# Quantised feed-forward tiles: narrow scalar work moved from GpSimd to VectorE, the scatter, the result and the down products moved in the queues

## The chip, the cores and the metric

The kernel runs on one core of one Trainium2 chip. The metric is device time in microseconds of one execution, the median of several. The engines are TensorE (PE), VectorE (DVE), ScalarE (ACT), GpSimd (POOL) and SyncE (SP, which here only issues DMAs). Each engine takes its instructions strictly in the order of its own queue; between engines they wait on semaphores.

## The reference

2048 rows (4 x 512) of width D = 512 go through two stages, each with a residual. The first is a routed expert layer, the second a feed-forward layer with 8-bit rows and ternary weights:

```python
x = x + xattn(layernorm(x), token_ids, ctx, ctx, ctx)   # one of 4 experts per row, by token id
x = x + ffn(layernorm(x), w_gate, w_up, w_down, ln_weight)

def activation_quant(x):                                # per row
    s = 127 / clip(max|x|, 1e-5)
    return clip(round(x * s), -128, 127) / s
def weight_quant(w):                                    # per matrix
    s = 1 / clip(mean|w|, 1e-5)
    return clip(round(w * s), -1, 1) / s
def bit_linear(x, w): return activation_quant(x) @ weight_quant(w).T
def ffn(x):                                             # F = 2048
    h = silu(bit_linear(x, w_gate)) * bit_linear(x, w_up)
    h = ln_weight * h * rsqrt(mean(h * h) + 1e-6)
    return bit_linear(h, w_down)
```

## The kernel before

**First half (to about 165 us of the span).** Rows are gathered in the order of their experts, in NS = 19 slots of 128 rows, and go through the expert layer; beside it the three weight matrices are loaded, rounded to -1, 0, 1 and transposed. The change touches this part only where the first two tiles of the second stage are prepared.

**Second half.** The 16 tiles (NT) of 128 rows go through the feed-forward layer. The hidden width 2048 is cut into NC = 4 chunks of 512. All engines run the same loop, `step(u, par)`, each in an order of its own that is written out by hand; `live(u)` says whether tile u exists, and `par` is the parity of u, which picks one of two buffers. A step works on several tiles at once. What follows names the pieces, with the line of their instruction.

*Preparation of tile u+2.* VectorE: `tile_stats` (L1210), `tile_mean` (mean and variance, L1217), `tile_var` (L1223 negates the mean into column 5 of `sx`, semaphore `b_neg`; L1224 adds epsilon to the variance, `b_ve`), `tile_max` (largest of the centred row, L1231, `b_max`), `tile_inv` (reciprocal, L1235), `tile_factor` (factor of the rounding, L1241, `b_f`), and `tile_qx` one step later (the cast of the rounded rows, L1249, behind which SyncE transposes them by DMA). ScalarE: `tile_xc` centres the row (L651), `tile_xi` rounds it (L658). GpSimd: `x_scalars` (variance to the power -1/2, L483, `b_r`, and a multiple of it, L485) and `x_steps` (steps of the row for gate and up, L493 and L496, `b_gu`).

*Chunks of tile u.* TensorE `gate_up` (L893, 4 + 4 products), ScalarE `silu` (L666, for chunk 0 behind `b_gu`), VectorE `hidden(u, c)` (silu times up, L1259, `hb_ok`), GpSimd `weigh(u, c)` (times the weights of the norm, L504, `hw_ok`), ScalarE `square` for two chunks at a time (sum of squares, L677, `sq_ok`), VectorE `hidden_max` for two chunks at a time (L1266). The silu, the square and the chunk of one step stand behind one another in ScalarE's order: silu 2, `tile_xc`, silu 3, `square(u, 0)`, then in the next step `square(u, 1)`, silu 0.

*Rounding of tile u-1.* GpSimd `h_scalars` (L511 sum, L513 root, `p_r`, L515 a multiple, `p_rk`) and `h_steps` (the step of the hidden row: L522, L524, L528). VectorE `hidden_both` (L1275), `hidden_inv` (L1280), `hidden_factor` (L1287, waits for `p_rk`). ScalarE `tile_qi` rounds all 2048 (L686). VectorE `hidden_q` casts them (L1295). SyncE `tile_qT` transposes them by DMA.

*Down products and output of older tiles.* TensorE `down(u, part)` (L908, a quarter of 16 products), VectorE `result` (product times step plus residual, L1303, `res_ok`), GpSimd `scatter` (a copy of the indices, L534, and the indirect DMA to the output, L537).

The orders of one step, where the change touches them:

- GpSimd: `h_scalars(u-1)`, weigh 0, weigh 1, `h_steps(u-1)`, weigh 2, `x_scalars(u+2)`, `x_steps(u+1)`, weigh 3, `scatter(u-3)`. `h_steps(u-1)` waits for `res_ok` of tile u-3, whose column of `sh` it writes over.
- VectorE: chunk 0, stats, `hidden_max(u-1, 1)`, mean, `tile_qx(u+1)`, `hidden_both`, `tile_var`, `hidden_inv`, `hidden_factor`, chunk 1, `result(u-3)`, `hidden_q(u-1)`, chunk 2, `tile_max`, `tile_inv`, chunk 3, `hidden_max(u, 0)`, `tile_factor(u+2)`.
- TensorE: chunk 0, last quarter of down of tile u-3, then chunks 1, 2, 3, behind each of them the next quarter of down of tile u-2. In step 17, ahead of the last tile's down products, 14 products whose output nobody reads (`KEEP_WARM`, L922).

## Time and profile before

| | |
|---|---|
| median of 3 runs | 358.94 us (357.74 to 359.38) |
| the profiled execution | 358.9 us, of which 357.2 us from the first to the last instruction (the span) |
| mean granted TensorE clock | 0.961 of full speed |
| busy, share of the span | PE 86%, DVE 72%, POOL 72%, ACT 56% |
| chain that ended last, by engine | POOL 40%, PE 29%, issue 12%, DVE 7% |
| first chunk of tile 0, last chunk of tile 15 (L1259) | 164.7 us, 335.6 us |

The busy shares are means over the whole span. "Chain that ended last" is followed back from the last instruction, at each step to what released it or to the instruction before it on its engine; "issue" is time in which an engine waited for nothing that the profile shows. A row of a timeline gives the start in us from the start of the span, the duration in us, the engine, the line and the operation, the tile written and the tiles read with their shapes, the count, and in brackets the idle time of the engine ahead of it and what ended it. A start can lie before the end of the row above: the write of one instruction overlaps the start of the next.

### The profile page before, as it was taken

How to read it: one execution, taken by the hardware profiler on the slowest of the kernel's cores; microseconds unless marked ns; L12 is line 12 of the kernel's file. 1: busy time of each engine (PE TensorE's matmuls, PEld its weight loads, DVE VectorE, ACT ScalarE, POOL GpSimd, SP SyncE). 2: the span in 40 equal slices, each digit the busy share in tenths (PEclk: the TensorE clock that was granted, in tenths of full speed). 3: DMA queues.
4: the chain of work that ended last, by engine and by line, in shares of the span. 5: the costliest groups of instructions: out<-in, count | busy, mean ns of one | idle time of the engine just before them, and what ended most of it. 6: DMA issues, size and time to landing. Idle time of an engine off the chain costs nothing.

```text
span 357.2 us, 5583 instructions
## 1 busy us (share of the span) xinstructions
PE 308.3 (86%) x1481; PEld 151.9 (43%) x1482; DVE 258.9 (72%) x579; ACT 201.1 (56%) x284; POOL 256.6 (72%) x340
## 2 busy tenths in 40 slices
PE   2628699999779999899679998999989999999693
PEld 2514465555445555454224443444434444444241
DVE  6875748566777787669978878878788787877630
ACT  3643367455532572624486666867668766677520
POOL 2263888875675785084777798999888988989851
PEclk9856899999999999999999999999999999999987
DMA  6782256765557378606553143342363432434351
GB/s 228 252 301 71 89 177 204 253 211 131 121 147 212 112 156 199 177 17 112 109 105 63 27 103 89 76 103 62 86 100 64 103 82 69 103 82 82 90 133 44
DMA packets 77710, 44.15 MB, mean 124 GB/s; under 512 B 68144, under 2 KB 68144, under 8 KB 77552
## 3 DMA queue, kind: packets, MB, share of 16 engines
q1 hardware_dynamic: 70320, 23.08, 30.1%
q10 hardware_dynamic: 4560, 11.54, 9.8%
q0 software_dynamic: 2800, 9.18, 7.9%
q8 instruction: 13, 0.21, 0.2%
q14 instruction: 17, 0.14, 0.1%
HBM read 22.81 MB, written 4.19 MB: 76 GB/s over the span
## 4 chain that ended last, share of the span: by engine, by line
POOL 40%; PE 29%; issue 12%; DVE 7%; DMA 2%; ACT 2%; POOLq 1%; DVEq 1%; ACTq 0%
PE psum L827 21%; POOL STAGE L504 18%; POOL out_dram L537 4%; POOL xn L468 3%; POOL sh L522 3%; PE psum L908 2%; POOL sh L513 2%; PE psum L818 2%; POOL sx L483 2%; PE psum L807 2%; DVE STAGE L1259 1%; DMA WT<-w_tern 1%; POOL sx L493 1%; DMA CT<-STAGE 1%; POOL sh L528 1%
## 5 line engine op out<-in xcount | busy, mean ns | idle before, releaser
L893 PE MATMUL psum<-WT,STAGE 128*128 128x512 bf16 x512 | 120.5, 379 | 5.1 <-DVE STAGE L1259 3.7
L504 POOL TENSOR_TENSOR STAGE<-STAGE 128x512 f32<-128x512 f32 x64 | 80.9, 1272 | 10.8 <-DVE STAGE L1259 10.8
L893 PEld LDWEIGHTS psum<-WT,STAGE 128*128 128x128 bf16 x512 | 49.5, 98 | 66.7 <-DVE STAGE L1259 5.7
L908 PE MATMUL psum<-WT,CT 128*128 128x512 bf16 x256 | 66.4, 387 | 10.3 <-DMA CT<-STAGE 10.3
L1259 DVE SCALAR_TENSOR_TENSOR STAGE<-psum,sx,STAGE 128x512 f32<-128x512 f32 x64 | 47.8, 749 | 14.2 <-ACT STAGE L666 13.6
L686 ACT ACTIVATE STAGE<-STAGE,sh 128x2048 int16<-128x2048 f32 (+1 forms) x17 | 32.2, 1901 | 45.0 <-DVE sh L1287 45.0
L827 PE MATMUL psum<-CT,hT 128*128 x228 | 52.3, 379 | 5.1 <-DVE hT L1110 5.1
L827 PE MATMUL psum<-CT,xT 128*128 x228 | 55.3, 395 | 0.2 <-issue 0.2
L666 ACT ACTIVATE STAGE<-psum,sx 128x512 f32<-128x512 f32 x64 | 43.1, 677 | 9.3 <-PE psum L893 5.2
L908 PEld LDWEIGHTS psum<-WT,CT 128*128 128x128 bf16 x256 | 24.4, 99 | 44.9 <-DMA CT<-STAGE 16.4
L1266 DVE TENSOR_REDUCE sh<-STAGE 128x1 f32<-128x1024 f32 x32 | 38.6, 1207 | 0.9 <-POOL STAGE L504 0.9
L468 POOL TENSOR_SCALAR xn<-X,mv,rx 128x512 f32<-128x512 f32 x16 | 36.7, 2293 | 1.7
L677 ACT ACTIVATE CT<-STAGE 128x1024 bf16<-128x1024 f32 x32 | 33.7, 1053 | 5.2 <-DVE STAGE L1259 5.1
L827 PEld LDWEIGHTS psum<-CT,hT 128*128 128x128 f16 x228 | 22.3, 98 | 28.6 <-issue 6.2
L827 PEld LDWEIGHTS psum<-CT,xT 128*128 128x128 f16 x228 | 23.0, 101 | 25.4 <-issue 4.4
L598 ACT ACTIVATE g_a<-psum,z_scale 128x512 f32<-128x512 f32 x19 | 13.1, 688 | 34.1 <-PE psum L827 34.1
L461 POOL TENSOR_TENSOR rx<-ve,half_neg 128x1 f32<-128x1 f32 x19 | 10.9, 571 | 28.9 <-DVE ve L1098 28.7
L1127 DVE SCALAR_TENSOR_TENSOR h_a<-psum,h_scale,g_a 128x512 f32<-128x512 f32 x19 | 14.2, 748 | 18.7 <-ACT g_a L598 18.7
L537 POOL DMA_INDIRECT out_dram<-CT,oidx x16 | 17.4, 1086 | 10.9 <-DVE CT L1303 6.7
L554 POOL TENSOR_SCALAR STAGE<-STAGE,wscale 128x2048 int32<-128x2048 f32 x12 | 23.5, 1967 | 1.1 <-DVE wscale L1349 1.1
L623 ACT ACTIVATE hT<-psum 128x512 f16<-128x512 f32 x19 | 11.3, 597 | 22.8 <-PE psum L818 22.8
L714 ACT ACTIVATE w_junk<-STAGE 128x2048 bf16<-128x2048 f32 x12 | 22.9, 1912 | 0.0
(155 smaller groups left out, 416.4 us busy)
## 6 DMA issues: line engine op xcount, KB each, us to landing
STAGE<-experts_dram SPq DMA_DIRECT2D x4, 1024.0 KB, 9.5
STAGE<-w_up_dram ACTq DMA_DIRECT2D x8, 512.0 KB, 4.0
STAGE<-w_down_dram ACTq DMA_DIRECT2D x8, 512.0 KB, 4.1
STAGE<-w_gate_dram SPq DMA_DIRECT2D x4, 512.0 KB, 6.7
STAGE<-w_gate_dram ACTq DMA_DIRECT2D x4, 512.0 KB, 3.7
STAGE<-ln_weight_dram ACTq DMA_DIRECT2D x1, 1024.0 KB, 4.6
CT<-STAGE SPq DMA_TRANSPOSE x17, 4.2
X<-x_dram,idx POOLq DMA_INDIRECT x16, 3.6
```

The costliest lines, as they stand in the source:

```text
L468: nc.gpsimd.tensor_scalar(xn[s % 2][:, :], x_rows(s), mv[:, s % 4, 0:1], col(rx, s % 4), ALU.subtract, ALU.mult).then_inc(xn_ok, 1)
L504: nc.gpsimd.tensor_tensor(hw[par][:, c * D:(c + 1) * D], h[:, c * D:(c + 1) * D], lnw[:, c * D:(c + 1) * D], ALU.mult).then_inc(hw_ok, 1)
L537: nc.gpsimd.indirect_dma_start(out, bass.IndirectOffsetOnAxis(ap=oidx[:, par:par + 1], axis=0), res[par], None).then_inc(out_ok[par], 16)
L554: nc.gpsimd.tensor_scalar(w_chunk(c).bitcast(I32), w_chunk(c), col(wscale, c // WN), 0.0, ALU.mult, ALU.add).then_inc(w_int, 1)
L666: nc.scalar.activation(g_b[n % RING], gate_ps[pair(n)], ACT.Silu, scale=sx[:, par, 6:7]).then_inc(gs_ok, 1)
L677: nc.scalar.activation(junk, h[:, half * F // 2:(half + 1) * F // 2], ACT.Square, accum_out=sh[:, par, half:half + 1]).then_inc(sq_ok, 1)
L686: nc.scalar.activation(qi[:, cols], hw[par][:, cols], ACT.Copy, scale=sh[:, par, 12:13]).then_inc(qi_ok, 1)
L827: last = nc.tensor.matmul(ps, rows[:, part * KC + k, :], CT[:, bass.ds(off + (cpart * KC + k) * D, D)], start=(n == 1), stop=(n == 3 * KC))
L893: last = nc.tensor.matmul(ps[pair(n)].rearrange("p (c i) -> p c i", i=P), qxT[par][:, k, :], block_w[:, k, :, :], start=(k == 0), stop=(k ...
L908: last = nc.tensor.matmul(d_ps[par].rearrange("p (c i) -> p c i", i=P), qT[par][:, k, :], rows_w[:, k, :, :], start=(k == 0), stop=(k == F ...
L1259: nc.vector.scalar_tensor_tensor(h[:, c * D:(c + 1) * D], up_ps[pair(n)], sx[:, par, 7:8], g_b[n % RING], ALU.mult, ALU.mult).then_inc(hb_ ...
L1266: nc.vector.tensor_reduce(sh[:, par, 5 + half:6 + half], hw[par][:, half * F // 2:(half + 1) * F // 2], AXX, ALU.max, apply_absolute_value ...
```

## The change

- GpSimd's `x_scalars` and `h_scalars` become `x_root` and `h_root`: the roots alone. The rows' steps (largest value times root, at least epsilon) are made by VectorE, in two new pieces: `tile_step`, between `tile_max` and `tile_inv`, semaphore `b_s`; and `hidden_step`, ahead of `hidden_inv`, semaphore `v_s`. The reciprocal is taken of the step, and the factor is reciprocal times root times 127. GpSimd's `x_steps` and `h_steps` keep one instruction each.
- `tile_var` no longer negates the mean. ScalarE's `tile_xc` computes mean minus row, and the sign goes into the constants for gate and up (`wq127`).
- The scatter moves from the end of GpSimd's step to behind its first weighing, one step later (`scatter(u-4)`).
- VectorE's `result(u-3)` moves from behind chunk 1 to behind chunk 2.
- The down products come one chunk later: quarters 2 and 3 of tile u-3 behind chunks 0 and 1, quarters 0 and 1 of tile u-2 behind chunks 2 and 3. The 14 products of step 17 move along, with another left operand.

The diff (declarations of semaphores left out):

```diff
--- before.py
+++ after.py
...
@@ -477,22 +475,18 @@
                 slot_xn(s)
                 gather(3 + s)
-            def x_scalars(u, par):
+            def x_root(u, par):
                 pool.wait_ge(b_ve, u + 1)
+                if past(u, 2):
+                    pool.wait_ge(b_f, u - 1)
                 nc.gpsimd.tensor_tensor(sx[:, par, 1:2], sx[:, par, 0:1], half_neg[:, :], ALU.pow).then_inc(b_r, 1)
-                pool.wait_ge(b_r, 2 * u + 1)
-                nc.gpsimd.tensor_scalar(sx[:, par, 2:3], sx[:, par, 1:2], QMAX / QUANT_EPS, 0.0,
-                                        ALU.mult, ALU.add).then_inc(b_r, 1)
             def x_steps(u, par):
-                pool.wait_ge(b_max, u + 1)
+                pool.wait_ge(b_s, u + 1)
                 if past(u, 2):
                     pool.wait_ge(hb_ok, NC * (u - 1))
-                nc.gpsimd.tensor_scalar(sx[:, par, 3:4], sx[:, par, 4:5], sx[:, par, 1:2], QUANT_EPS,
-                                        ALU.mult, ALU.max).then_inc(b_a, 1)
-                pool.wait_ge(b_a, u + 1)
                 nc.gpsimd.tensor_scalar(sx[:, par, 6:8], wq127[:, 0:2], sx[:, par, 3:4], None,
                                         ALU.mult).then_inc(b_gu, 1)
@@ -504,28 +498,24 @@
                 nc.gpsimd.tensor_tensor(hw[par][:, c * D:(c + 1) * D], h[:, c * D:(c + 1) * D],
                                         lnw[:, c * D:(c + 1) * D], ALU.mult).then_inc(hw_ok, 1)
-            def h_scalars(u, par):
+            def h_root(u, par):
                 s = sh[:, par, :]
                 pool.wait_ge(sq_ok, 2 * (u + 1))
                 nc.gpsimd.tensor_scalar(s[:, 2:3], s[:, 0:1], s[:, 1:2], F * RMS_EPS, ALU.add, ALU.add).then_inc(p_v, 1)
                 pool.wait_ge(p_v, u + 1)
+                if past(u, 2):
+                    pool.wait_ge(v_f, u - 1)
                 nc.gpsimd.tensor_tensor(s[:, 3:4], s[:, 2:3], half_neg[:, :], ALU.pow).then_inc(p_r, 1)
-                pool.wait_ge(p_r, u + 1)
-                nc.gpsimd.tensor_scalar(s[:, 4:5], s[:, 3:4], float(F) ** 0.5 * QMAX / QUANT_EPS, 0.0,
-                                        ALU.mult, ALU.add).then_inc(p_rk, 1)
             def h_steps(u, par):
                 s = sh[:, par, :]
-                pool.wait_ge(v_m, u + 1)
-                nc.gpsimd.tensor_scalar(s[:, 9:10], s[:, 7:8], s[:, 3:4], float(F) ** 0.5, ALU.mult, ALU.mult).then_inc(p_a, 1)
-                pool.wait_ge(p_a, 2 * u + 1)
-                nc.gpsimd.tensor_scalar(s[:, 10:11], s[:, 9:10], QUANT_EPS, 0.0, ALU.max, ALU.add).then_inc(p_a, 1)
-                pool.wait_ge(p_a, 2 * u + 2)
+                pool.wait_ge(v_s, u + 1)
                 if past(u, 2):
                     pool.wait_ge(res_ok, u - 1)
-                nc.gpsimd.tensor_scalar(s[:, 11:12], s[:, 10:11], wq127[:, 2:3], None, ALU.mult).then_inc(p_d, 1)
+                nc.gpsimd.tensor_scalar(s[:, 11:12], s[:, 9:10], wq127[:, 2:3], float(F) ** 0.5,
+                                        ALU.mult, ALU.mult).then_inc(p_d, 1)
             def scatter(u, par):
@@ -545,7 +535,7 @@
                     gather(s)
                 u = t - FIRST - 1
                 if u in (0, 1):
-                    x_scalars(u, u)
+                    x_root(u, u)
                 if u == 1:
                     x_steps(0, 0)
                 for c in QUANT.get(t, []):
@@ -557,24 +547,25 @@
             def step(u, par):
                 if live(u - 1):
-                    h_scalars(u - 1, 1 - par)
+                    h_root(u - 1, 1 - par)
                 if live(u):
                     weigh(u, par, 0)
+                if live(u - 4):
+                    scatter(u - 4, par)
+                if live(u):
                     weigh(u, par, 1)
                 if live(u - 1):
...
                     weigh(u, par, 2)
                 if live(u + 2):
-                    x_scalars(u + 2, par)
+                    x_root(u + 2, par)
                 if live(u + 1):
                     x_steps(u + 1, 1 - par)
                 if live(u):
                     weigh(u, par, 3)
-                if live(u - 3):
-                    scatter(u - 3, 1 - par)
-
-            for u in range(NT + 3):
+
+            for u in range(NT + 4):
                 step(u, u % 2)
@@ -644,11 +635,12 @@
             def tile_xc(u, par):
-                act.wait_ge(b_neg, u + 1)
+                act.wait_ge(b_mv, u + 1)
                 if past(u, 1):
                     act.wait_ge(b_xi, u)
-                nc.scalar.activation(xc, X1[:, u * D:(u + 1) * D], ACT.Identity, bias=sx[:, par, 5:6]).then_inc(b_xc, 1)
+                nc.scalar.activation(xc, X1[:, u * D:(u + 1) * D], ACT.Identity, scale=-1.0,
+                                     bias=mvb[:, par, 0:1]).then_inc(b_xc, 1)
             def tile_xi(u, par):
@@ -911,21 +903,19 @@
                     last.then_inc(d_ok, 1)
             def step(u, par):
-                if live(u):
-                    gate_up(u, par, 0)
-                if live(u - 3):
-                    down(u - 3, 1 - par, NC - 1)
-                if u == NT + 1:
-
-                    pe.wait_ge(hb_ok, NC * NT)
-                    for _ in range(KEEP_WARM):
-                        last = nc.tensor.matmul(y_ps[0], qT[1 - par][:, 0, :], WT[:, down0:down0 + D], start=True, stop=True)
-                    last.then_inc(kept_warm, 1)
-                for c in range(1, NC):
+                for c in range(NC):
                     if live(u):
                         gate_up(u, par, c)
-                    if live(u - 2):
-                        down(u - 2, par, c - 1)
+                    if c < 2 and live(u - 3):
+                        down(u - 3, 1 - par, c + 2)
+                    if u == NT + 1 and c == 2:
+
+                        pe.wait_ge(hb_ok, NC * NT)
+                        for _ in range(KEEP_WARM):
+                            last = nc.tensor.matmul(y_ps[0], WT[:, down0:down0 + P], WT[:, down0:down0 + D], start=True, stop=True)
+                        last.then_inc(kept_warm, 1)
+                    if c >= 2 and live(u - 2):
+                        down(u - 2, par, c - 2)
             for i in range(2):
@@ -1219,27 +1209,36 @@
             def tile_var(u, par):
                 dve.wait_ge(b_mv, u + 1)
                 if past(u, 2):
-                    dve.wait_ge(b_r, 2 * (u - 1))
-                nc.vector.tensor_scalar(sx[:, par, 5:6], mvb[:, par, 0:1], -1.0, None, ALU.mult).then_inc(b_neg, 1)
+                    dve.wait_ge(b_r, u - 1)
                 nc.vector.tensor_scalar(sx[:, par, 0:1], mvb[:, par, 1:2], LN_EPS, None, ALU.add).then_inc(b_ve, 1)
             def tile_max(u, par):
                 dve.wait_ge(b_xc, u + 1)
                 if past(u, 2):
-                    dve.wait_ge(b_a, u - 1)
+                    dve.wait_ge(b_s, u - 1)
                 nc.vector.tensor_reduce(sx[:, par, 4:5], xc, AXX, ALU.max, apply_absolute_value=True).then_inc(b_max, 1)
+            def tile_step(u, par):
+
+                dve.wait_ge(b_max, u + 1)
+                dve.wait_ge(b_r, u + 1)
+                if past(u, 2):
+                    dve.wait_ge(b_gu, u - 1)
+                nc.vector.tensor_scalar(sx[:, par, 3:4], sx[:, par, 4:5], sx[:, par, 1:2], QUANT_EPS,
+                                        ALU.mult, ALU.max).then_inc(b_s, 1)
+
             def tile_inv(u, par):
-                dve.wait_ge(b_max, u + 1)
-                nc.vector.reciprocal(sx[:, par, 8:9], sx[:, par, 4:5]).then_inc(b_inv, 1)
+                dve.wait_ge(b_s, u + 1)
+                nc.vector.reciprocal(sx[:, par, 8:9], sx[:, par, 3:4]).then_inc(b_inv, 1)
             def tile_factor(u, par):
                 dve.wait_ge(b_inv, u + 1)
-                dve.wait_ge(b_r, 2 * (u + 1))
-                nc.vector.tensor_scalar(sx[:, par, 9:10], sx[:, par, 8:9], QMAX, sx[:, par, 2:3],
-                                        ALU.mult, ALU.min).then_inc(b_f, 1)
+                if past(u, 2):
+                    dve.wait_ge(b_xi, u - 1)
+                nc.vector.tensor_scalar(sx[:, par, 9:10], sx[:, par, 8:9], sx[:, par, 1:2], QMAX,
+                                        ALU.mult, ALU.mult).then_inc(b_f, 1)
             def tile_qx(u, par):
                 dve.wait_ge(b_xi, u + 1)
@@ -1271,20 +1270,29 @@
                 dve.wait_ge(hm_ok, 2 * (u + 1))
                 if past(u, 2):
-                    dve.wait_ge(p_a, 2 * (u - 1))
+                    dve.wait_ge(v_s, u - 1)
                 nc.vector.tensor_tensor(s[:, 7:8], s[:, 5:6], s[:, 6:7], ALU.max).then_inc(v_m, 1)
+
+            def hidden_step(u, par):
+                s = sh[:, par, :]
+
+                dve.wait_ge(v_m, u + 1)
+                dve.wait_ge(p_r, u + 1)
+                if past(u, 2):
+                    dve.wait_ge(p_d, u - 1)
+                nc.vector.tensor_scalar(s[:, 9:10], s[:, 7:8], s[:, 3:4], QUANT_EPS / float(F) ** 0.5,
+                                        ALU.mult, ALU.max).then_inc(v_s, 1)
             def hidden_inv(u, par):
                 s = sh[:, par, :]
-                dve.wait_ge(v_m, u + 1)
-                nc.vector.reciprocal(s[:, 8:9], s[:, 7:8]).then_inc(v_i, 1)
+                dve.wait_ge(v_s, u + 1)
+                nc.vector.reciprocal(s[:, 8:9], s[:, 9:10]).then_inc(v_i, 1)
             def hidden_factor(u, par):
                 s = sh[:, par, :]
                 dve.wait_ge(v_i, u + 1)
-                dve.wait_ge(p_rk, u + 1)
-                nc.vector.tensor_scalar(s[:, 12:13], s[:, 8:9], QMAX, s[:, 4:5], ALU.mult, ALU.min).then_inc(v_f, 1)
+                nc.vector.tensor_scalar(s[:, 12:13], s[:, 8:9], s[:, 3:4], QMAX, ALU.mult, ALU.mult).then_inc(v_f, 1)
             def hidden_q(u, par):
                 for i, cols, _ in halves(u):
@@ -1345,9 +1353,10 @@
                     link(nc.vector.tensor_reduce(col(wmean, w), wtot_ps[:, 0:WN], AXX, ALU.add))
                     link(nc.vector.tensor_scalar(col(wmean, w), col(wmean, w), 1.0 / (D * F), QUANT_EPS,
                                                  ALU.mult, ALU.max))
-                    link(nc.vector.tensor_scalar(col(wq127, w), col(wmean, w), 1.0 / QMAX, None, ALU.mult))
+                    link(nc.vector.tensor_scalar(col(wq127, w), col(wmean, w), (-1.0 if w < 2 else 1.0) / QMAX, None, ALU.mult))
                     nc.vector.reciprocal(col(wscale, w), col(wmean, w)).then_inc(w_mean, 1)
                 if u - 1 in (0, 1):
+                    tile_step(u - 1, u - 1)
                     tile_inv(u - 1, u - 1)
                     tile_factor(u - 1, u - 1)
                 slot_hl(t)
@@ -1379,23 +1388,24 @@
                 if live(u + 2):
                     tile_var(u + 2, par)
                 if live(u - 1):
+                    hidden_step(u - 1, 1 - par)
                     hidden_inv(u - 1, 1 - par)
                     hidden_factor(u - 1, 1 - par)
...
                 if u == 0:
                     clamp(3 * WN - 2)
-                if live(u - 3):
-                    result(u - 3, 1 - par)
                 if live(u - 1):
                     hidden_q(u - 1, 1 - par)
...
                 if u == 0:
                     slot_add(NS - 1)
+                if live(u - 3):
+                    result(u - 3, 1 - par)
                 if live(u + 2):
                     tile_max(u + 2, par)
-                if live(u + 2):
+                    tile_step(u + 2, par)
                     tile_inv(u + 2, par)
                 if live(u):
                     hidden(u, par, 3)
```

## Rows read from the trace of the kernel before

**Rows 1.** Timeline of GpSimd, one tile of the steady loop.
```profile
243.61 0.31 POOL L511 TENSOR_SCALAR sh<-sh 128x1 f32<-128x1 f32 x1
...
244.78 0.19 POOL L515 TENSOR_SCALAR sh<-sh 128x1 f32<-128x1 f32 x1
244.94 2.50 POOL L504 TENSOR_TENSOR STAGE<-STAGE 128x512 f32<-128x512 f32 x2
247.54 0.65 POOL L522 TENSOR_SCALAR sh<-sh 128x1 f32<-128x1 f32 x1
...
248.60 0.31 POOL L528 TENSOR_SCALAR sh<-sh,wq 128x1 f32<-128x1 f32 x1
248.87 1.27 POOL L504 TENSOR_TENSOR STAGE<-STAGE 128x512 f32<-128x512 f32 x1
250.10 0.57 POOL L483 TENSOR_TENSOR sx<-sx,half_neg 128x1 f32<-128x1 f32 x1
...
251.44 0.31 POOL L496 TENSOR_SCALAR sx<-wq,sx 128x2 f32<-128x2 f32 x1
```

**Rows 2.** Timeline of VectorE, the same tile.
```profile
241.53 0.75 DVE L1259 SCALAR_TENSOR_TENSOR STAGE<-psum,sx,STAGE 128x512 f32<-128x512 f32 x1 [0.98 <-ACT STAGE L666]
...
244.00 0.26 DVE L1249 CAST STAGE<-STAGE 128x512 bf16<-128x512 int16 x1
...
244.37 0.15 DVE L1280 RECIPROCAL sh<-sh 128x1 f32<-128x1 f32 x1
...
245.08 0.21 DVE L1287 TENSOR_SCALAR sh<-sh 128x1 f32<-128x1 f32 x1 [0.56 <-POOL sh L515]
245.28 0.75 DVE L1259 SCALAR_TENSOR_TENSOR STAGE<-psum,sx,STAGE 128x512 f32<-128x512 f32 x1
245.95 0.74 DVE L1303 SCALAR_TENSOR_TENSOR CT<-psum,sh,X 128x512 f32<-128x512 f32 x1
247.37 0.69 DVE L1295 CAST STAGE<-STAGE 128x2048 bf16<-128x2048 int16 x1 [0.67 <-ACT STAGE L686]
247.97 0.75 DVE L1259 SCALAR_TENSOR_TENSOR STAGE<-psum,sx,STAGE 128x512 f32<-128x512 f32 x1
...
249.35 0.16 DVE L1235 RECIPROCAL sx<-sx 128x1 f32<-128x1 f32 x1
249.53 0.75 DVE L1259 SCALAR_TENSOR_TENSOR STAGE<-psum,sx,STAGE 128x512 f32<-128x512 f32 x1
```

**Rows 3.** Timeline of VectorE, first chunks of steps 1, 3, 14 and 15.
```profile
176.26 0.75 DVE L1259 SCALAR_TENSOR_TENSOR STAGE<-psum,sx,STAGE 128x512 f32<-128x512 f32 x1
...
197.65 0.75 DVE L1259 SCALAR_TENSOR_TENSOR STAGE<-psum,sx,STAGE 128x512 f32<-128x512 f32 x1 [0.99 <-ACT STAGE L666]
...
318.40 0.75 DVE L1259 SCALAR_TENSOR_TENSOR STAGE<-psum,sx,STAGE 128x512 f32<-128x512 f32 x1 [0.99 <-ACT STAGE L666]
...
328.31 0.75 DVE L1259 SCALAR_TENSOR_TENSOR STAGE<-psum,sx,STAGE 128x512 f32<-128x512 f32 x1 [1.07 <-ACT STAGE L666]
```

**Rows 4.** Windows: stretch; length, busy us of PE, PEld, DVE, ACT, POOL; clock, DMA.
```profile
176.00:187.00 11.00, 7.67 (x34) 3.11 (x35) 8.48 (x20) 6.96 (x11) 8.48 (x14) 1.00 0.59 108
241.53:307.41 65.88, 62.87 (x289) 27.75 (x289) 52.31 (x115) 46.96 (x67) 59.21 (x97) 1.00 0.41 85
```

**Rows 5.** Timeline of ScalarE, two instructions of step 0, one of the steady loop.
```profile
173.10 1.06 ACT L677 ACTIVATE CT<-STAGE 128x1024 bf16<-128x1024 f32 x1 [2.43 <-DVE STAGE L1259]
...
174.16 0.67 ACT L666 ACTIVATE STAGE<-psum,sx 128x512 f32<-128x512 f32 x1
...
245.33 2.00 ACT L686 ACTIVATE STAGE<-STAGE,sh 128x2048 int16<-128x2048 f32 x1 [2.65 <-DVE sh L1287]
```

**Rows 6.** Timeline of VectorE, the last tile's factor.
```profile
341.33 0.21 DVE L1287 TENSOR_SCALAR sh<-sh 128x1 f32<-128x1 f32 x1 [1.30 <-POOL sh L515]
```

**Rows 7.** Timelines of GpSimd and VectorE, a scatter and a cast.
```profile
319.29 1.10 POOL L537 DMA_INDIRECT out_dram<-CT,oidx  x1 [0.29 <-POOL oidx L534]
...
320.19 0.28 DVE L1249 CAST STAGE<-STAGE 128x512 bf16<-128x512 int16 x1
```

6 lines of the change are left out of this document (2 added, 4 removed).

## Prediction

> **What bounds the kernel now.** I read the table of slices first: from the middle of the span on, VectorE, ScalarE and GpSimd are all seven to nine tenths busy and TensorE nine, so no sum of busy time names the limit; something periodic does. The chain that ended last is nearly all GpSimd there. So I took one tile out of the GpSimd timeline [rows 1]. From `h_scalars` to the factors of the next tile no row has an idle note: in steady state GpSimd runs back to back. The VectorE rows of the same tile [rows 2] have waits on others, so it follows. The first chunks of steps 3 and 14 [rows 3] give the length of a tile, (318.40 - 197.65) / 11 = 10.98 us. The windows [rows 4] put a floor under any relief of GpSimd: in six tiles (65.88 us) TensorE was busy 62.87, which is 10.48 per tile. All that could be gained in the loop is 0.5 us a tile.
>
> **What the change takes from GpSimd.** `h_scalars` loses L515, 244.94 - 244.78 = 0.16. `h_steps` loses its first two instructions, 248.60 - 247.54 = 1.06. `x_scalars` and `x_steps` lose one each: the root of L483 ends at 250.10 + 0.57 = 250.67 and L496 starts at 251.44, so 0.77 becomes about 0.1, or 0.7 less. Together 1.9 us a tile: GpSimd would need 9.1 in place of 10.98 [rows 1]. Taken alone that makes TensorE the bound.
>
> A part of the 1.06 was no arithmetic. L522 lasted 0.65 and ended at 248.19; VectorE's cast L1295 ran from 247.37 to 248.06 [rows 1, 2]. That step no longer lies behind a pair of weighings in my schedule below, and waits idle; I price the new one-instruction `h_steps` at L528's 0.27 to the next start, and at 0.65 for the upper bound.
>
> **What it adds to VectorE.** `tile_step` and `hidden_step`, one narrow instruction each, and away goes the negation of the mean (L1223, about 0.06 of the line of small instructions). A narrow operation with a per-row operand took 0.21 (L1287) and a reciprocal 0.15 to 0.16 [rows 2]. They are small; what matters is where they wait. VectorE's queue is in order, so what stands behind a waiting one waits too. Two orders change.
>
> First, `tile_step(u+2)` stands ahead of `hidden(u, 3)`, and waits for `b_r`, the root that GpSimd makes in `x_root(u+2)`, which stands behind `weigh(u, 2)`. Before, only `tile_factor` (L1241), behind `hidden(u, 3)` and `hidden_max`, waited for it. So now the fourth chunk of VectorE can't start until GpSimd has finished the third weighing and the root. Behind `hidden(u, 3)` wait `weigh(u, 3)`, and on ScalarE `square(u, 1)`, and behind that, in ScalarE's order, `silu(u+1, 0)`, without which the next step can't start.
>
> Second, `result(u-3)` moves from behind `hidden(u, 1)` to behind `hidden(u, 2)`, while GpSimd's `h_steps(u-1)`, between `weigh(u, 1)` and `weigh(u, 2)`, still waits for `res_ok` of just that tile. `hidden(u, 2)` stands behind `hidden_q(u-1)`, which waits for ScalarE's `tile_qi(u-1)`. So the third weighing now comes after rounding (2.00), cast, third chunk and result.
>
> Put together as one loop, from the start of `hidden(u, 0)` = 0:
> - The old reciprocal L1280 starts at 244.37 - 241.53 = 2.84; `hidden_step` takes that place. GpSimd's root is in by then, since the fourth weighing of the step before runs from about 11.1 to 12.4 of that step and the root ends some 0.6 into this one. Then 0.21, 0.03, 0.16, 0.03, 0.21: the factor is ready at 3.48.
> - ScalarE starts 0.04 later and takes 2.00 [rows 2, 5]: 5.52. The cast starts at 5.56, the third chunk 247.97 - 247.37 = 0.60 behind it at 6.16, `result` about 0.67 behind (as L1303 stands behind its chunk, 245.95 - 245.28), at 6.83, and ends (0.74 long) at 7.57.
> - GpSimd starts `h_steps` 0.10 later (what VectorE needed behind L515: 244.97 to 245.08), 7.67; `weigh(u, 2)` at 7.94; the root 250.10 - 248.87 = 1.23 later, 9.17; its end 9.74.
> - `tile_step` at 9.85, 0.24 to the reciprocal, 0.18 to the chunk (249.53 - 249.35): `hidden(u, 3)` starts at 10.27 and ends at 11.02. Today it starts at 249.53 - 241.53 = 8.00.
> - `square(u, 1)` at 11.06, `silu(u+1, 0)` 174.16 - 173.10 = 1.06 behind it at 12.12 and 0.67 long [rows 5], next `hidden(u+1, 0)` at 12.83.
>
> So 12.83 us against 10.98: 1.85 more a tile, although GpSimd has 3.7 us to spare in it. The scatter (1.10 and its copy) and the fourth `weigh` lie in the wait for others, at no cost; if that cover were gone it would cost nothing either until GpSimd's 9.1 pass the loop. The down products one chunk later have cover from the transposed tile's landing, for TensorE now has 12.83 - 10.48 = 2.3 us of its own idle time, so that move gains nothing. `b_mv` in place of `b_neg` for ScalarE's `tile_xc` is some 0.06 earlier in an operation that nobody waits for here: nothing.
>
> In steps 1 and 2 no result is awaited by `h_steps`. There `weigh(u, 2)` starts behind `hidden(u, 2)`, 6.91 + 0.10 = 7.01; root over at 8.81, `hidden(u, 3)` at 9.34, the next step at 11.90. Two of them are 23.8 against 197.65 - 176.26 = 21.4 [rows 3]: 2.4 more. Step 0 has the same wait behind the root, with weight work around it: between nothing and 1.4 (9.34 - 8.00), I take 0.6. In step 14 no tile is left to prepare; its chain, with `result` ahead of the third weighing, gives about 9.7 against 328.31 - 318.40 = 9.91, so 0.2 less.
>
> **The end.** After the last weighing `h_root(15)` no longer stands behind a scatter. VectorE's factor waited 1.30 for it [rows 6]; 0.24 of that goes to `hidden_step` in the chain, and 1.06 is gained; I take 1.0 off, as keep-warm products end at about the time that the tile lands.
>
> **Sum.** 0.6 + 2.4 + 11 x 1.85 (20.4) - 0.2 - 1.0 = +22.2. The profiled execution took 358.9 us (span 357.2 and 1.7 around it), equal to the median of the runs, 358.94. 358.9 + 22.2 = 381.1, so 381.
>
> **A rule against the row.** The new place of the scatter, behind `weigh(u, 0)`, is 2.5 to 3.6 us into the step, just where VectorE's small cast L1249 runs (2.47). In the trace such a cast ran beside a scatter, 0.28 us long, with the DMA instruction in progress from 319.29 to 320.39 [rows 7]. The Trainium skill (SBUF — State Buffer, on the shared GpSimd/Vector port) says that the pair of ports is an exclusive lock held for a whole instruction, and that a VectorE operation in a two-port mode keeps GpSimd from writing descriptors. By that rule a cast behind the scatter would wait for its end, and the factor with it. From rows: up to 3.6 - 2.5 = 1.1 more in 12 steps, 13, so 394. By the row it is 0.
>
> **Rivals.**
> 1. Both waits hold: 381. For it: each is in an in-order queue, and each loop closes over work that rows show. Chance 0.80.
> 2. Only the wait behind the root binds (GpSimd's wait for `result` is met earlier than I put it): every step like 1 and 2, 11.90, so 11 x 0.92 = 10.1, +11.9 in all: 371. Chance 0.06. Against it: the cast and the result come 3 us behind `weigh(u, 1)`'s chunk.
> 3. Only the wait for `result` binds. Then `hidden(u, 3)` follows `result` by today's 249.53 - 247.97 = 1.56 and starts at 6.83 + 1.56 = 8.39, and the step closes at 9.14 + 0.04 + 1.06 + 0.67 + 0.04 = 10.95: no change, 359. Chance 0.03.
> 4. The other side: both waits are met ahead and the 1.9 us pay. Tiles fall to TensorE's 10.48: 12 x 0.5 + 1.0 = 7 less, 352. It decides if the root for tile u+2 is ready when `tile_max(u+2)` ends, by 249.35 in today's tile; but even today the root starts at 250.10, and the weighing ahead of it can't start before the third chunk. Chance 0.05.
> 5. The cast waits for the scatter: 394. Chance 0.03.
> 6. TensorE's clock falls, as it idles 2.3 us a step. Against it: from 176 to 187 it was busy 7.67 of 11 us and was granted 1.00 throughout, its level of 2.4 GHz [rows 4]. A tenth of its products at half speed would add 1.0 to 10.48, still hidden below 12.83; so it costs only where it falls for whole steps: four steps of 2 x 10.48 = 21 add 33, so 414. Chance 0.03.
>
> **Range.** Likeliest case alone: `h_steps` at 0.65 adds 0.38 x 11 = 4; the big cast beginning while `weigh(u, 1)` still runs adds up to 0.2 a step, 2.5; dependencies 0.1 shorter at three places take 3.5 off; step 0 is -0.6 or +0.8. So 377 to 388. With rival 2's near side: 372 to 389. A difference under 0.5% (1.8 us) can't be told from no change in this measurement. Slower by more: 0.80 + 0.06 + 0.03 + 0.03 = 0.92; faster 0.05; same 0.03.
>
> **What would show it.** Right: `hidden(u, 3)` in the VectorE rows starts over 10 us into the step, and ahead of it, at `tile_step`, idle time of about 1.7 us released by GpSimd's root; `h_steps` on GpSimd idle about 2 us and released by `result`'s line; `square(u, 1)` waits for VectorE; first chunks 12.8 apart in steps 3 to 13; TensorE idle over 2 us a step at clock 1.00; last factor not waiting for a scatter. GpSimd's busy time falls by nearly 16 x 1.5. Wrong: first chunks 10.5 to 11 apart. The prediction fails if the third weighing and the root don't stand between the third and fourth chunk.

## The result: 22.8 us slower

The changed kernel takes 381.68 us (median of 4 runs, 380.33 to 382.26) against 358.88 us; the ratio is 1.0638, 95% interval 1.0613 to 1.0663. The prediction was 381, range 372 to 389.

The profiled execution took 381.62 us with a span of 379.9; before, 358.9 with 357.2. Three parts of its page: busy time by engine, and of the costliest groups the products of gate and up, the weighing and the squares (the last part of a row is the idle time ahead of the group and what ended it).

```profile
PE 314.7 (83%) x1481; PEld 153.1 (40%) x1482; DVE 263.9 (69%) x595; ACT 199.6 (53%) x284; POOL 233.0 (61%) x260
...
L885 PE MATMUL psum<-WT,STAGE 128*128 128x512 bf16 x512 | 124.9, 390 | 28.1 <-DMA STAGE<-STAGE 22.5
L498 POOL TENSOR_TENSOR STAGE<-STAGE 128x512 f32<-128x512 f32 x64 | 81.2, 1269 | 37.9 <-DVE STAGE L1258 37.6
...
L669 ACT ACTIVATE CT<-STAGE 128x1024 bf16<-128x1024 f32 x32 | 33.7, 1053 | 37.6 <-DVE STAGE L1258 37.6
```

GpSimd's busy time fell as meant, from 72% of the span to 233.0 us, 61%. But GpSimd stood idle for 37.9 us ahead of its weighings, nearly all of it until one of VectorE's chunks was there, and ScalarE for 37.6 ahead of its squares. TensorE, too, now has 28.1 us of idle time ahead of gate and up, 22.5 of it released by the DMA of the transposed rows. That is the same size as the slowdown, and so it has to be tested as a cause.

Where the time went can be read from the starts of each tile's first chunk (L1259 before, L1258 after), step by step:

| steps | before | after | difference | predicted |
|---|---|---|---|---|
| 0 | 11.53 | 12.02 | +0.5 | +0.6 |
| 1 and 2 | 10.46, 10.93 | 11.85, 11.85 | +2.3 | +2.4 |
| 3 to 13, each | 10.98 | 12.84 | | |
| 3 to 13, together | 120.75 | 141.24 | +20.5 | +20.4 |
| 14 | 9.91 | 9.81 | -0.1 | -0.2 |
| first chunk of step 15 to the end of the span | 28.9 | 28.4 | -0.5 | -1.0 |

Together 22.7 us, the difference of the spans. One step of VectorE answers to [rows 2]: start, duration, instruction, and in brackets the idle time ahead of it.

```profile
238.91 0.75 DVE L1258 SCALAR_TENSOR_TENSOR STAGE<-psum,sx,STAGE 128x512 f32<-128x512 f32 x1 [0.55 <-ACT STAGE L658]
...
241.75 0.21 DVE L1283 TENSOR_SCALAR sh<-sh 128x1 f32<-128x1 f32 x1
...
242.20 0.21 DVE L1295 TENSOR_SCALAR sh<-sh 128x1 f32<-128x1 f32 x1
242.37 0.75 DVE L1258 SCALAR_TENSOR_TENSOR STAGE<-psum,sx,STAGE 128x512 f32<-128x512 f32 x1
244.48 0.69 DVE L1303 CAST STAGE<-STAGE 128x2048 bf16<-128x2048 int16 x1 [1.35 <-ACT STAGE L678]
245.09 0.74 DVE L1258 SCALAR_TENSOR_TENSOR STAGE<-psum,sx,STAGE 128x512 f32<-128x512 f32 x1
245.75 0.74 DVE L1311 SCALAR_TENSOR_TENSOR CT<-psum,sh,X 128x512 f32<-128x512 f32 x1
246.41 0.68 DVE L1220 TENSOR_REDUCE sx<-STAGE 128x1 f32<-128x512 f32 x1
248.77 0.21 DVE L1228 TENSOR_SCALAR sx<-sx 128x1 f32<-128x1 f32 x1 [1.69 <-issue]
249.02 0.16 DVE L1233 RECIPROCAL sx<-sx 128x1 f32<-128x1 f32 x1
249.20 0.75 DVE L1258 SCALAR_TENSOR_TENSOR STAGE<-psum,sx,STAGE 128x512 f32<-128x512 f32 x1
...
251.74 0.75 DVE L1258 SCALAR_TENSOR_TENSOR STAGE<-psum,sx,STAGE 128x512 f32<-128x512 f32 x1 [0.55 <-ACT STAGE L658]
```

Counted from the first chunk at 238.91: `hidden_step` (L1283) starts at 2.84, the factor (L1295) is ready at 3.50, the cast starts at 5.57, the third chunk at 6.18, `result` (L1311) at 6.84; then `tile_step` (L1228) stands idle for 1.69 and starts at 9.86, and the fourth chunk starts at 10.29. The forecast had 2.84, 3.48, 5.56, 6.16, 6.83, 9.85 and 10.27. The note at `tile_step` names "issue" where one would expect GpSimd: the root's end is in the next fence.

```profile
243.22 1.26 POOL L498 TENSOR_TENSOR STAGE<-STAGE 128x512 f32<-128x512 f32 x1 [0.60 <-DVE STAGE L1258]
246.66 0.27 POOL L517 TENSOR_SCALAR sh<-sh,wq 128x1 f32<-128x1 f32 x1 [2.19 <-DVE CT L1311]
246.89 1.26 POOL L498 TENSOR_TENSOR STAGE<-STAGE 128x512 f32<-128x512 f32 x1
248.12 0.57 POOL L483 TENSOR_TENSOR sx<-sx,half_neg 128x1 f32<-128x1 f32 x1
248.69 0.30 POOL L490 TENSOR_SCALAR sx<-wq,sx 128x2 f32<-128x2 f32 x1
250.03 1.28 POOL L498 TENSOR_TENSOR STAGE<-STAGE 128x512 f32<-128x512 f32 x1 [1.05 <-DVE STAGE L1258]
```

In the changed kernel, as against [rows 1], GpSimd has time: `h_steps` (L517) waits 2.19 us for `result`, which ended at 245.75 + 0.74 = 246.49. Behind it the third weighing, and the root L483, which ends at 248.69, 0.08 ahead of `tile_step`. The fourth weighing waits 1.05 more for the fourth chunk. ScalarE closes the loop:

```profile
249.98 1.06 ACT L669 ACTIVATE CT<-STAGE 128x1024 bf16<-128x1024 f32 x1 [2.74 <-DVE STAGE L1258]
...
251.04 0.67 ACT L658 ACTIVATE STAGE<-psum,sx 128x512 f32<-128x512 f32 x1
```

`square(u, 1)` waits 2.74 for the fourth chunk, `silu(u+1, 0)` follows 1.06 behind it, and the next first chunk comes at 251.74, 12.83 after the one before.

### The profile page after: what moved, and what is told of

Read it like the earlier page. It is cut to its first block and busy times, and to the rows that moved or that the text cites. A ratio compares the mean times of both kernels' runs of the same rounds, so it can differ in the third digit from the quotient of the medians.

```text
span 379.9 us, 5561 instructions
## 1 busy us (share of the span) xinstructions
PE 314.7 (83%) x1481; PEld 153.1 (40%) x1482; DVE 263.9 (69%) x595; ACT 199.6 (53%) x284; POOL 233.0 (61%) x260
## 5 line engine op out<-in xcount | busy, mean ns | idle before, releaser
L885 PE MATMUL psum<-WT,STAGE 128*128 128x512 bf16 x512 | 124.9, 390 | 28.1 <-DMA STAGE<-STAGE 22.5
L498 POOL TENSOR_TENSOR STAGE<-STAGE 128x512 f32<-128x512 f32 x64 | 81.2, 1269 | 37.9 <-DVE STAGE L1258 37.6
L819 PE MATMUL psum<-CT,hT 128*128 x228 | 54.0, 388 | 5.2 <-DVE hT L1100 5.2
L1258 DVE SCALAR_TENSOR_TENSOR STAGE<-psum,sx,STAGE 128x512 f32<-128x512 f32 x64 | 47.9, 748 | 8.7 <-ACT STAGE L658 8.0
L669 ACT ACTIVATE CT<-STAGE 128x1024 bf16<-128x1024 f32 x32 | 33.7, 1053 | 37.6 <-DVE STAGE L1258 37.6
L900 PEld LDWEIGHTS psum<-WT,CT 128*128 128x128 bf16 x256 | 25.6, 100 | 35.8 <-issue 4.1
L819 PEld LDWEIGHTS psum<-CT,hT 128*128 128x128 f16 x228 | 22.7, 100 | 29.8 <-issue 8.3
L1303 DVE CAST STAGE<-STAGE 128x2048 bf16<-128x2048 int16 (+1 forms) x17 | 11.3, 663 | 22.2 <-ACT STAGE L678 22.2
L517 POOL TENSOR_SCALAR sh<-sh,wq 128x1 f32<-128x1 f32 x16 | 5.2, 326 | 31.7 <-DVE CT L1311 31.5
L614 ACT ACTIVATE hT<-psum 128x512 f16<-128x512 f32 x19 | 11.3, 597 | 24.7 <-PE psum L810 24.7
```

The lines of the kernel that those rows point to most:

```text
L498: nc.gpsimd.tensor_tensor(hw[par][:, c * D:(c + 1) * D], h[:, c * D:(c + 1) * D], lnw[:, c * D:(c + 1) * D], ALU.mult).then_inc(hw_ok, 1)
L669: nc.scalar.activation(junk, h[:, half * F // 2:(half + 1) * F // 2], ACT.Square, accum_out=sh[:, par, half:half + 1]).then_inc(sq_ok, 1)
L819: last = nc.tensor.matmul(ps, rows[:, part * KC + k, :], CT[:, bass.ds(off + (cpart * KC + k) * D, D)], start=(n == 1), stop=(n == 3 * KC))
L885: last = nc.tensor.matmul(ps[pair(n)].rearrange("p (c i) -> p c i", i=P), qxT[par][:, k, :], block_w[:, k, :, :], start=(k == 0), stop=(k ...
L900: last = nc.tensor.matmul(d_ps[par].rearrange("p (c i) -> p c i", i=P), qT[par][:, k, :], rows_w[:, k, :, :], start=(k == 0), stop=(k == F ...
L1258: nc.vector.scalar_tensor_tensor(h[:, c * D:(c + 1) * D], up_ps[pair(n)], sx[:, par, 7:8], g_b[n % RING], ALU.mult, ALU.mult).then_inc(hb_ ...
```

## The experiments

In this section "the lock" is short for what the prediction cites of the shared ports: a VectorE instruction that needs the ports shared with GpSimd waits until GpSimd's instruction in progress has ended. The theory: two waits in VectorE's in-order queue make the step longer. `tile_step` waits for GpSimd's root ahead of the fourth chunk, and `result`, for which GpSimd's `h_steps` waits, stands behind the third chunk. The rivals: TensorE's wait for the transposed rows (A), the late result alone (B), the two new instructions and the lock on VectorE's casts (C). All ratios are against runs of the kernel before on the same chip (its median was 357.8 to 358.7), with the 95% interval behind them; a difference in us between two edited kernels can cross chips.

### One of VectorE's two orders undone

```diff
                 if live(u + 2):
                     tile_max(u + 2, par)
-                    tile_step(u + 2, par)
-                    tile_inv(u + 2, par)
                 if live(u):
                     hidden(u, par, 3)
                     hidden_max(u, par, 0)
                 if live(u + 2):
+                    tile_step(u + 2, par)
+                    tile_inv(u + 2, par)
                     tile_factor(u + 2, par)
```

> The changed kernel with one thing undone in VectorE's order: tile_step and tile_inv of tile u+2 stand behind hidden(u, 3) and hidden_max(u, 0) instead of ahead of them. All the rest of the change stays, the late result too. Theory (two waits in VectorE's in-order queue, the root behind the third weighing and the result behind the third chunk): the fourth chunk follows tile_max and starts at 8.2 into the step instead of 10.3, the step closes at 8.93 + 0.04 + 1.06 + 0.67 + 0.04 = 10.74 instead of 12.83. 11 steps x 2.1 = 23, steps 1 and 2 some 1.4 each, step 0 0.5: 26 less than the changed kernel's 381.7, so 356. Rival A (TensorE's wait for the transposed rows, 22.5 us in the costliest groups of the changed kernel, is the cause; it hangs on the cast behind the first chunk, which this edit leaves where it is): 381. Rival B (only the late result costs): at most 1 or 2 us less, 380.

Measured: 357.95 us, 0.9983 of the kernel before (0.9966 to 0.9999). Rivals A and B are out: the edit touches neither the cast of the rows nor the result, and 23.7 us go; TensorE's own wait for the transposed rows fell with them, from 19.8 to 5.0 us over steps 3 to 13. Steps 4 to 13 are 11.01 to 11.04 long, 0.28 over the sum. VectorE's rows of one:

```profile
251.33 0.75 DVE L1258 SCALAR_TENSOR_TENSOR STAGE<-psum,sx,STAGE 128x512 f32<-128x512 f32 x1 [0.30 <-ACT STAGE L658]
...
253.80 0.46 DVE L1248 CAST STAGE<-STAGE 128x512 bf16<-128x512 int16 x1
...
259.62 0.74 DVE L1258 SCALAR_TENSOR_TENSOR STAGE<-psum,sx,STAGE 128x512 f32<-128x512 f32 x1
```

The fourth chunk starts 8.29 into the step. The small cast (L1248) took 0.46 in place of 0.26, as GpSimd's first weighing was in progress: the lock, which the sum had left out. In step 3 it still took 0.26, and that step is 10.79 long. The wait of `h_steps` for the result stays here, 2.19 a tile; what the late result still costs in this kernel is what the run with both orders undone takes off it, 9.7 us.

The other order, alone:

```diff
                 if u == 0:
                     clamp(3 * WN - 2)
+                if live(u - 3):
+                    result(u - 3, 1 - par)
                 if live(u - 1):
                     hidden_q(u - 1, 1 - par)
                 if live(u):
                     hidden(u, par, 2)
                 if u == 0:
                     slot_add(NS - 1)
-                if live(u - 3):
-                    result(u - 3, 1 - par)
```

> The changed kernel with one thing undone: result(u-3) stands behind hidden(u, 1) again, ahead of hidden_q(u-1). tile_step stays ahead of hidden(u, 3). Theory: h_steps on GpSimd no longer waits for the result, steps 3 to 13 become like steps 1 and 2 (11.85 measured in place of 12.83): 11 x 0.98 = 10.8 less, 371. Rival A (TensorE's wait for the transposed rows): 381. Rival B (only the late result costs): back to about 359.

Measured: 369.62 us, 1.0309 (1.0292 to 1.0326). Steps 3 to 13 are 11.85 to 11.87 long, but for one of 12.01, just as steps 1 and 2. GpSimd's `h_steps` no longer waits for the result:

```profile
242.36 0.72 POOL L517 TENSOR_SCALAR sh<-sh,wq 128x1 f32<-128x1 f32 x1
243.70 1.27 POOL L498 TENSOR_TENSOR STAGE<-STAGE 128x512 f32<-128x512 f32 x1 [0.61 <-DVE STAGE L1258]
```

What bounds the third weighing now is the third chunk (0.61 idle). Undone alone, the two orders give 23.7 and 12.1 us back (381.68 less 357.95 and 369.62).

### Both undone

The two edits above together.

> The changed kernel with both orders undone: tile_step and tile_inv behind hidden(u, 3) and hidden_max(u, 0), result behind hidden(u, 1). What stays is the relief of GpSimd by 1.9 us a tile, the scatter behind the first weighing and the later down products. Theory: VectorE's chain would close at about 10.1, GpSimd needs 9.1, so TensorE's 10.4 to 10.5 a tile bounds the loop: 11 x (12.83 - 10.48) + 2 x 1.4 + 0.5 = 29 less than 381.7, so 352, faster than the kernel before by 7. Rival A: 381. Rival C (the two new instructions on VectorE and the lock between its casts and GpSimd eat the relief): 358 to 360, no change against before.

Measured: 348.22 us, 0.9709 (0.9690 to 0.9729), 10.4 us faster than the kernel before and 4 faster than expected. Steps 1 to 13 are 10.16 to 10.19 long. The two edits alone add up to 35.8, together they gave 33.5. Rival C is out as an account of the whole: the two instructions are there, and the relief pays. The lock hardly shows in this loop (the small cast takes 0.26 or 0.27 in steps 1 to 13), so this run doesn't price it. Two rows of VectorE, two of ScalarE, and one window of 100 us (busy us of PE, PEld, DVE, ACT, POOL; clock; DMA):

```profile
237.53 0.75 DVE L1258 SCALAR_TENSOR_TENSOR STAGE<-psum,sx,STAGE 128x512 f32<-128x512 f32 x1 [0.31 <-ACT STAGE L658]
...
247.69 0.75 DVE L1258 SCALAR_TENSOR_TENSOR STAGE<-psum,sx,STAGE 128x512 f32<-128x512 f32 x1 [0.30 <-ACT STAGE L658]
```

```profile
278.96 0.69 ACT L658 ACTIVATE STAGE<-psum,sx 128x512 f32<-128x512 f32 x1 [0.16 <-PE psum L885]
...
310.04 0.69 ACT L658 ACTIVATE STAGE<-psum,sx 128x512 f32<-128x512 f32 x1 [0.70 <-PE psum L885]
```

```profile
200.00:300.00 100.00, 99.66 (x463) 44.96 (x461) 88.63 (x195) 77.16 (x110) 84.42 (x108) 1.00 0.44 90
```

TensorE is back to back at clock 1.00, and its eight products of gate and up and four of down repeat every 2.59 us, 10.36 a tile. The floor of 10.48 in the prediction was busy time of a loop that still had waits, and too high. VectorE can run at 10.17 for as long as TensorE is ahead, and the lead is eaten: from 279 us on a silu of each step waits for its products, 0.16, 0.34, 0.52 and 0.70 us, 0.18 more each time. The loop ends before these waits make a step longer.

### From the other side

VectorE's order as in the changed kernel; GpSimd's root of tile u+2 earlier:

```diff
                 if live(u - 4):
                     scatter(u - 4, par)
+                if live(u + 2):
+                    x_root(u + 2, par)
                 if live(u):
                     weigh(u, par, 1)
                 ...
                 if live(u):
                     weigh(u, par, 2)
-                if live(u + 2):
-                    x_root(u + 2, par)
```

> The changed kernel with VectorE's order untouched (tile_step ahead of hidden(u, 3), result behind hidden(u, 2)); only on GpSimd the root of tile u+2 moves from behind the third weighing to behind the scatter, ahead of the second weighing, so it is ready about 4.2 into the step. Theory: the wait at tile_step goes without VectorE's order being changed. The fourth chunk follows result 6.83 + 0.67 + 0.68 (largest) + 0.24 (step) + 0.18 = 8.6, and the step closes at 8.6 + 0.75 + 0.04 + 1.06 + 0.67 + 0.04 = 11.2; the kernel with tile_step moved back ran 0.28 a step over such a sum, so 11.2 to 11.5 in place of 12.83, steps 1 and 2 about 10.7: 11 x 1.5 + 2 x 1.15 + 0.5 = 19 less than 381.7, so 362 (359 to 365). Rival E (it is the two more narrow instructions ahead of the fourth chunk that cost, not the wait): 380.

Measured: 358.52 us, 1.0011 (0.9992 to 1.0029). The loop is as summed: 11.18 in steps 3 to 13, 10.52 and 10.51 in steps 1 and 2. `tile_step` carries no idle note:

```profile
249.43 0.21 DVE L1228 TENSOR_SCALAR sx<-sx 128x1 f32<-128x1 f32 x1
```

The total is 3.5 below the 362 expected, and just outside its range: I had set the steps up to 0.3 too long, and the end is 27.1 us in place of 28.4, as tile 14's down products took 3.63 us and not 5.31 (told below). The narrow instructions ahead of the fourth chunk cost little, 11.18 a step against 11.02 with them behind it; waiting there was the cost, 1.65 a step.

### Parts alone on the kernel before

The late result alone, moved as in the change:

```diff
                     clamp(3 * WN - 2)
-                if live(u - 3):
-                    result(u - 3, 1 - par)
                 ...
                     slot_add(NS - 1)
+                if live(u - 3):
+                    result(u - 3, 1 - par)
```

> The kernel before with one part of the change alone: result(u-3) behind hidden(u, 2) instead of behind hidden(u, 1). Theory: GpSimd's L528 waits for it until 7.67 into the step, the third weighing starts at 7.94, the narrow operations and the fourth weighing follow, then scatter and root, and the factor is ready at 15.33; as it is due at 3.48 of the next step, the step becomes 11.85 in place of 10.98. 11 to 12 x 0.87 = 10, so 369. Rival A (TensorE's wait for the transposed rows is the cause; nothing of theirs is moved here) and rival D (the late result is covered): 359.

Measured: 369.79 us, 1.0316 (1.0298 to 1.0333); steps of 11.87 to 11.92, where 11.85 was summed. GpSimd's L528 now waits, where it had no idle note [rows 1]:

```profile
241.20 0.31 POOL L528 TENSOR_SCALAR sh<-sh,wq 128x1 f32<-128x1 f32 x1 [1.03 <-DVE CT L1303]
241.46 1.27 POOL L504 TENSOR_TENSOR STAGE<-STAGE 128x512 f32<-128x512 f32 x1
```

The late down products alone, TensorE's `step` as a whole as in the change (the diff is shown in part):

```diff
-                    if live(u - 2):
-                        down(u - 2, par, c - 1)
+                    if c < 2 and live(u - 3):
+                        down(u - 3, 1 - par, c + 2)
+                    if c >= 2 and live(u - 2):
+                        down(u - 2, par, c - 2)
```

> The kernel before with one part alone: the down products one chunk later (with the keep-warm products moved along). Theory: TensorE's wait for the transposed rows ahead of each first down quarter (0.4 to 0.6 a tile) goes, but GpSimd's 10.98 a tile bounds the loop and TensorE was not awaited: the wait only moves, 358 to 359. Rival K (TensorE's wait was on the chain of each tile): 11 x 0.4 to 0.6 less, 352 to 354.

Measured: 358.98 us against 357.76, 1.0038 (1.0024 to 1.0052): nothing gained, 1.2 us lost. The wait of TensorE for a transposed tile is still there, only for another one, the rows of the next tile ahead of gate and up:

```profile
PE psum L893 <- DMA STAGE<-STAGE: 4.6, 10, 0.5
```

The scatter alone:

```diff
                     weigh(u, par, 0)
+                if live(u - 4):
+                    scatter(u - 4, par)
                 ...
                     weigh(u, par, 3)
-                if live(u - 3):
-                    scatter(u - 3, 1 - par)
```

> The kernel before with one part alone: the scatter behind the first weighing, one step later. Theory: GpSimd's work is not less, 10.98 a tile, and back to back in the loop, so the loop stays within 0.1 of it; at the end the last root no longer stands behind a scatter, 0.5 to 1.1 less. 357 to 358.5, hardly to be told from no change. Rival G (the scatter ahead of the root was on the critical chain of each tile): 1.7 us less in some tiles, below 350.

Measured: 358.04 us, 0.9996 (0.9978 to 1.0013): no change. Two things hide under it. In steps 2 to 13 the small cast took 0.71 to 0.73 behind a weighing, and yet steps 3 to 13 are 10.92 to 10.99 long. The earlier root spares VectorE the 0.56 us that it waited in [rows 2], the longer cast takes most of that up, and GpSimd is still the bound. And in steps 14 and 15 the narrow maximum (L1276 here) took 1.22 and 1.13 in place of 0.15, which ate most of the gain at the end; the section on the narrow maximum below has the cause.

Only the arithmetic of the change (steps and factors on VectorE, the sign in constants), all orders as before. To the changed kernel the two edits of VectorE's order are made, and the last two diffs are taken back:

> Of the change only the arithmetic: steps and factors on VectorE, the sign in the constants. All orders as in the kernel before: tile_step and tile_inv behind hidden(u, 3), result behind hidden(u, 1), scatter at the end of GpSimd's step, down products early. Theory: GpSimd's relief of 1.9 us a tile is worth what was hoped as far as TensorE's 10.36 allows; the factor, behind scatter and root, is due at about 10.2 plus the lock on casts: steps of 10.4 to 10.6, 351 to 353, so most of the gain of the kernel with both orders undone comes from here. Rival C (the relief is eaten by VectorE's two instructions and the lock): 358.

Measured: 350.62 us, 0.9790 (0.9762 to 0.9818). Most steps are 10.17 to 10.23 long, but two are 11.2 to 11.3 and one 10.43. In the two long ones the maximum of two narrow tensors, L1276, took 1.26 and 1.22 us in place of 0.15. The first of them, and GpSimd at that time:

```profile
250.72 1.26 DVE L1276 TENSOR_TENSOR sh<-sh 128x1 f32<-128x1 f32 x1
```

```profile
250.71 1.25 POOL L498 TENSOR_TENSOR STAGE<-STAGE 128x512 f32<-128x512 f32 x1
```

It ended with the weighing. So relief and orders part cleanly: the arithmetic alone is worth 7.8 us, and the two orders on VectorE made a loss of it.

### Looking for a faster one

Both orders undone, and the down products early again:

> The kernel with both orders of VectorE undone (348.2 us), and the down products too as in the kernel before, one chunk earlier. It asks what the later down products bring once the step is short. Theory: each tile's first down quarter waits about 0.4 for the transposed rows as in the kernel before, which TensorE, the bound at 10.36 a tile, has no room for: up to 11 x 0.4 = 4 more, 350 to 352. Rival F (TensorE's lead of several chunks covers it): 348.

Measured: 349.24 us, 0.9758 (0.9730 to 0.9787), with the late ones 0.9709 (0.9690 to 0.9729), on another chip. The intervals meet: the late down products bring about half a per cent once TensorE is the bound, and by the intervals it can be next to nothing or one per cent. Neither forecast was quite right. Steps 1 to 6 are 10.17 to 10.19 long, as the rival had it; then the lead is used up, and steps 8 to 14 are 10.36 on average, TensorE's pace.

Both orders undone, and `h_steps` behind the third weighing:

```diff
-                if live(u - 1):
-                    h_steps(u - 1, 1 - par)
                 if live(u):
                     weigh(u, par, 2)
+                if live(u - 1):
+                    h_steps(u - 1, 1 - par)
```

> The kernel with both orders of VectorE undone (348.2), and GpSimd's h_steps behind the third weighing instead of ahead of it, out of the way of VectorE's big cast (there L517 lasted 0.73). Theory: VectorE's steps fall from 10.17 to about 10.0, but TensorE is back to back at 10.36 a tile, so its lead is eaten sooner and nothing is left of it: 347 to 348.5. Rival J (GpSimd or VectorE was still the bound): 346 or less.

Measured: 351.13 us, 0.9795 (0.9775 to 0.9814): about 3 us slower than without the edit, a miss. Steps 2 to 13 are 10.37 to 10.44 long. In the steady loop the small cast now falls on a weighing in every tile:

```profile
249.83 0.47 DVE L1248 CAST STAGE<-STAGE 128x512 bf16<-128x512 int16 x1
```

Before the edit such a cast took 0.26 (at 240.00). That this makes up most of the 0.25 a step is read from the rows, not shown by a run of its own; but the rows of this run go with it: in step 1 the cast still took 0.26 and the step 10.19, in step 2 it took 0.45 and the step 10.39.

The same, with the maximum by an operand (the diff is in the next section):

> All that looked good together: both orders of VectorE undone, h_steps behind the third weighing, hidden_both as a tensor-scalar maximum. Theory: TensorE bounds the loop at 10.36 a tile, the end may be 0 to 0.7 shorter: 347 to 348.5, about 0.97 of the kernel before. Rival J: 346 or less.

Measured: 351.30 us, 0.9803 (0.9785 to 0.9821), a miss too and no better; the steps are 10.43 to 10.49 from step 2 on. The fastest kernel of the study stays the one with both orders undone, 348.22.

### A narrow maximum that took 0.89 us

In step 15 of the changed kernel VectorE's `hidden_both` (L1274) took six times its length, and GpSimd's first weighing ran beside it:

```profile
353.41 0.89 DVE L1274 TENSOR_TENSOR sh<-sh 128x1 f32<-128x1 f32 x1
```

```profile
353.02 1.26 POOL L498 TENSOR_TENSOR STAGE<-STAGE 128x512 f32<-128x512 f32 x1
```

It began 0.39 into the weighing and ended with it (354.28 and 354.30). The edit takes one of its two tensors as the operand of each row:

```diff
-nc.vector.tensor_tensor(s[:, 7:8], s[:, 5:6], s[:, 6:7], ALU.max)
+nc.vector.tensor_scalar(s[:, 7:8], s[:, 5:6], s[:, 6:7], None, ALU.max)
```

> The changed kernel, with hidden_both as a tensor-scalar maximum (one tensor, the other half's largest as the operand of each row) instead of a maximum of two tensors. In step 15 of the changed kernel this narrow instruction lasted 0.89 us in place of 0.15 and ended with GpSimd's weighing. Theory (two SBUF tensors as inputs make it wait for a GpSimd instruction in progress): 0.15 to 0.2 in all 16, 0.7 less at the end, 381.0. Rival H (any small VectorE instruction would wait there, or it is chance): some instance near 0.9 remains, 381.7.

Measured: 381.72 us, 1.0652 (1.0625 to 1.0679), as the changed kernel. All 16 instances last 0.20 to 0.22, the one in step 15 too, beside the same weighing:

```profile
353.48 0.21 DVE L1274 TENSOR_SCALAR sh<-sh 128x1 f32<-128x1 f32 x1
```

So the form makes it wait. In all runs this maximum of two tensors began within a weighing and well before its end nine times; it then took 0.64 to 1.26 and ended with the weighing. With an operand it began within one twice, here and in the run before this section, and took 0.21 both times. What runs on GpSimd counts too: in the kernel before, ten of these maxima began with 0.51 us left of GpSimd's narrow root (L513, 128x1, also a tensor-tensor) and took 0.15 all the same, as did those in the changed kernel's loop that began within a scatter.

The time didn't follow. Each of the 16 is 0.06 longer, and the steps went from 12.83 to 12.88, 0.6 over eleven of them. And the 0.6 gained in step 15 were lost at VectorE's big cast. The big cast, of the changed kernel and of this one:

```profile
357.07 0.69 DVE L1303 CAST STAGE<-STAGE 128x2048 bf16<-128x2048 int16 x1 [1.36 <-ACT STAGE L678]
```

```profile
356.46 1.29 DVE L1303 CAST STAGE<-STAGE 128x2048 bf16<-128x2048 int16 x1 [1.35 <-ACT STAGE L678]
```

It starts 0.61 earlier, and so falls on GpSimd's second weighing (355.91 to 357.19), takes 1.29, and the third chunk behind it starts at 357.67, in the changed kernel at 357.68. One wait behind GpSimd was traded for another.

That the profiled execution is 1.2 us shorter all the same (380.45 for 381.62) comes from the products that follow, tile 14's down products. Here they are in the changed kernel, in this one, and in the kernel before:

```profile
362.10 5.31 PE L900 MATMUL psum<-WT,CT 128*128 128x512 bf16 x16 [3.22 <-DMA CT<-STAGE]
```

```profile
362.07 3.63 PE L900 MATMUL psum<-WT,CT 128*128 128x512 bf16 x16 [3.18 <-DMA CT<-STAGE]
```

```profile
339.38 5.31 PE L908 MATMUL psum<-WT,CT 128*128 128x512 bf16 x16 [3.19 <-DMA CT<-STAGE]
```

After nearly the same idle time the 16 products took 5.31, 3.63 and 5.31 us. Where they took 5.31 the granted clock over them was 0.68 of full speed, 1.2 GHz for a part of the stretch, otherwise 1.00, 2.4 GHz throughout. The changed kernel and the one before are alike in this, so it is no part of the 22.8 us. Such a fall decides on up to 1.7 us, and it could explain a part of the 1 to 2 us between runs of one kernel, which no run here tests.

## Why the prediction was right

**The bound.** It was read rightly that GpSimd ran back to back and that relief alone could pay only down to TensorE's time. That time was 0.12 a tile too high (10.48 for 10.36), without consequence for the forecast.

**The relief.** Expected from 10.98 to 9.1, the short gaps between instructions included. In a window over steps 3 to 13 GpSimd is busy 107.4 us before and 90.2 in the changed kernel, 9.8 and 8.2 a tile: 1.6 less. The one-instruction `h_steps` took 0.27 as priced, since it no longer runs beside the big cast.

**Two waits in place of it.** Both were where the forecast put them; VectorE's and ScalarE's starts in the loop were met within 0.02 us. GpSimd's are 0.08 late at `h_steps` (7.75 into the step for 7.67) and 0.04 at the third weighing and the root; `tile_step` starts 0.08 behind the root's end where 0.11 was set, which evens that out. The chain of waits over steps 3 to 13 has them (waiting group, who released it, us in total, times, longest):

```profile
POOL sh L517 <- DVE CT L1311: 24.1, 11, 2.2
...
PE psum L885 <- DMA STAGE<-STAGE: 19.8, 11, 2.9
DVE sx L1228 <- issue: 18.5, 11, 1.7
```

2.19 a tile for the result, 1.68 a tile ahead of `tile_step`, and for TensorE 1.8. The last is an effect: in the run where only the order of `tile_step` changed it fell to 0.5 a tile (5.0 us in all).

**The rivals.** Rival 2, only the root's wait, is what the run with the early result showed: 11.85 a step, 369.6 us, where 371 had been worked out. Rival 3, only the result's wait, is what the runs with `tile_step` late and with the root early showed: 11.02 and 11.18 a step and 358 and 358.5 us, where 10.95 and 359 had been worked out. Rival 4, both covered, gave 348.2 where 352 had been worked out. Of rival 5, the cast behind the scatter, the changed kernel shows the opposite:

```profile
241.43 1.19 POOL L527 DMA_INDIRECT out_dram<-CT,oidx  x1 [0.29 <-POOL oidx L524]
```

```profile
241.39 0.26 DVE L1248 CAST STAGE<-STAGE 128x512 bf16<-128x512 int16 x1
```

The cast started just ahead of the scatter and took its usual 0.26; the scatter took 1.19 in place of 1.10. The Trainium skill's rule (SBUF — State Buffer, Who interferes with whom: the shared port pair is an exclusive lock) is right of weighings and casts, as the rows above show, but a scatter in progress did not hold a cast up: 0.28 in [rows 7].

**The clock.** Rival 6 came true in part and cost nothing. Three of the eleven steps had a granted clock of 0.87; here is the step of the loop without and one with it, and the products that waited in each:

```profile
251.74:264.74 13.00, 10.79 (x50) 4.56 (x49) 9.13 (x21) 7.72 (x12) 8.32 (x11) 1.00 0.32 71
264.74:277.56 12.82, 10.47 (x41) 4.22 (x40) 9.12 (x20) 7.71 (x12) 8.32 (x11) 0.87 0.50 73
```

```profile
257.70 1.90 PE L885 MATMUL psum<-WT,STAGE 128*128 128x512 bf16 x8 [2.21 <-DMA STAGE<-STAGE]
...
270.71 3.58 PE L885 MATMUL psum<-WT,STAGE 128*128 128x512 bf16 x8 [2.35 <-DMA STAGE<-STAGE]
```

After 2.21 us of idle time the eight products took 1.90, after 2.35 us 3.58 in the other, where the granted clock from 270.71 to 274.10 was 0.50, 1.2 GHz. The step was 12.82 long all the same: TensorE had the time. (The one of 13.00 had clock 1.00 and a fourth chunk that waited 0.17 for its products.)

**The terms.** Step 0, steps 1 and 2, the loop and step 14 were each within 0.1 us. Only the end was off, -0.5 for -1.0, and there the forecast had the wrong path. It took the 1.0 from the factor of tile 15. That factor no longer waits, as forecast, but in both profiled executions the chain that ended last doesn't pass through it: it runs through tile 14's factor, its rounding, cast and transpose, its 16 down products and TensorE's products behind them, back to back. Before, tile 14's factor waited for a root that stood behind a scatter:

```profile
332.09 0.21 DVE L1287 TENSOR_SCALAR sh<-sh 128x1 f32<-128x1 f32 x1 [1.51 <-POOL sh L515]
```

It starts 3.78 into step 15 (first chunk at 328.31, [rows 3]), in the changed kernel 3.28 (354.78 less 351.50), and that is the 0.5. Without the 0.74 that the maximum lost to the weighing it would have been 1.2. That the term came out at half its size and not at nothing is luck.

**The parts at no cost.** The down products were costed at nothing; alone they made the kernel 0.4% slower (1.2 us, clear of the noise, but under the 1.8 us that the prediction called no change); the scatter at nothing in the loop, and it was 0.04%, within the noise. Of its gain at the end 0.2 us is left when it is moved alone, as the maximum falls on weighings there.

## What to carry to other kernels

Moving a small operation to an engine with time to spare moves its waits along: before pricing its 0.2 us, list what stands behind it in the new queue, and where in the other engine's queue the value it needs is made. When a busy engine is relieved, and a value crosses between two in-order queues within a step, write the loop out from one chunk to the next; here such a sum from rows of before met VectorE's starts within 0.02 us and GpSimd's within 0.08, while busy times pointed the other way. An idle group of the size of the slowdown (TensorE's 22.5 us) may be its effect: undo the suspected order alone and see whether it goes. Price the end of a kernel on the chain that ends last, not on a wait that happens to stand near it.

## What the runs showed of the hardware

- A narrow VectorE maximum of two SBUF tensors waits for the end of a GpSimd weighing in progress, a tensor-tensor of 128x512 (0.89 and 1.26 us in place of 0.15, and 0.64 to 1.26 in nine cases in all). As a tensor-scalar with an operand per row it doesn't (0.20 to 0.22, twice with a weighing in progress). The Trainium skill (SBUF — State Buffer, Who interferes with whom) says this of VectorE instructions with two SBUF inputs against a GpSimd instruction that reads SBUF. The rows with weighings agree, and in them an operand per row doesn't count as such an input; a narrow tensor-tensor of GpSimd with 0.51 us left held the maximum up in none of ten cases (0.15), which the skill's sentence doesn't set apart.
- A VectorE cast of int16 to bf16 waits likewise for a weighing (128x512: 0.44 to 0.47 or 0.71 to 0.73 for 0.26, depending on how much of the weighing is left), and a GpSimd narrow operation that starts beside a big cast ends behind it (0.65 to 0.73 for 0.27). Neither held for the scatter's DMA instruction: a cast took 0.28 with it in progress [rows 7], and 0.26 when it started 0.04 ahead of it.
- What such a wait costs depends on the bound of the loop: nothing where GpSimd bounds it (a cast of 0.71 to 0.73, steps of 10.92 to 10.99), some 0.2 a step with both orders undone (a cast of 0.45).
- After nearly the same idle time of TensorE (3.18 to 3.22 us, and again 2.21 to 2.35) the granted clock fell in some cases and not in others.
